# Ten steps of unread products on ones in place of six, with the order of steps and the PSUM banks laid out anew

## The edit

It sets ten steps of products on ones in place of six. The first, of 12 products, and the size of the second stay. The second moves from the middle of the attention stage (behind `key_rows:2.0`) to `turn_second:0`, near the end. Behind `last_dense:3` come three steps, of 4, 2 and 2 products, where there was one of 1. All engines' lists and the bank table are laid out anew, most of all from the attention on; the first three loads are in another order. No arithmetic that is read changes.

```diff
-WARM_UPS = (12, 2, 5, 1, 3, 1,)
+WARM_UPS = (12, 2, 1, 2, 2, 2, 2, 4, 2, 2,)
...
 SCHEDULE = {
     "sync": """
-        load_turned:0 load_qk_weights:0.1 load_qk_weights:0 load_attention_weights:0 load_turned:1 load_tail_weights:0
+        load_qk_weights:0 load_turned:0 load_qk_weights:0.1 load_attention_weights:0 load_turned:1 load_tail_weights:0
...
     "tensor": """
-        key_rows:2.0 warm_up:0.1 turn_maxima:2.1 turn_heads:1.0 project_values:3 key_rows:2.1 turn_first:0
...
-        neighbours:2.4 hidden_r:2.4 hidden_n:2.4 turn_second:0 input_r:2.4 input_z:2.4 input_n:2.4 turn_last:1
-        second_dense:0 hidden_z:3.4 second_sums:0 hidden_r:3.4 warm_up:0.2 neighbours:3.4 warm_up:0.3 hidden_n:3.4
-        turn_second:1 turn_last:2 input_r:3.4 second_dense:1 input_z:3.4 input_n:3.4 last_sums:0 second_sums:1
-        turn_second:2 first_dense:0 second_dense:2 first_dense:0.1 second_sums:2 last_dense:0 last_sums:1 turn_last:3
-        first_dense:1 turn_last:3.1 first_dense:1.1 last_sums:2 last_dense:1 turn_second:3 first_dense:2
-        second_dense:3 first_dense:2.1 second_sums:3 last_dense:2 turn_second:3.1 warm_up:0.4 second_dense:3.1
-        last_sums:3 first_dense:3 second_sums:3.1 first_dense:3.1 last_dense:3 last_sums:3.1 first_dense:3.2
-        first_dense:3.3 last_dense:3.1 warm_up:0.5
+        hidden_z:2.4 hidden_n:2.4 hidden_r:2.4 warm_up:0.1 turn_second:0 input_r:2.4 turn_last:1 second_dense:0
+        input_z:2.4 input_n:2.4 warm_up:0.2 second_sums:0 hidden_r:3.4 warm_up:0.3 hidden_z:3.4 warm_up:0.4
+        neighbours:3.4 hidden_n:3.4 turn_second:1 turn_last:2 input_r:3.4 input_z:3.4 second_dense:1 input_n:3.4
+        last_sums:0 second_sums:1 warm_up:0.5 turn_second:2 first_dense:0 second_dense:2 first_dense:0.1 second_sums:2
+        last_dense:0 last_sums:1 turn_last:3 first_dense:1 turn_last:3.1 first_dense:1.1 last_sums:2 last_dense:1
+        turn_second:3 first_dense:2 second_dense:3 first_dense:2.1 warm_up:0.6 second_sums:3 last_dense:2
+        turn_second:3.1 last_sums:3 second_dense:3.1 first_dense:3 second_sums:3.1 first_dense:3.1 last_dense:3
+        warm_up:0.7 last_sums:3.1 warm_up:0.8 first_dense:3.2 first_dense:3.3 last_dense:3.1 warm_up:0.9
...
 BANKS = (
-    hid:2.1 y3:2 hid:3.1 y3:3 hs:3.1 hid:3.2 warm:0.5
+    d2:3.1 warm:0.7 hs:3.1 hid:3.2 warm:0.9
...
+    z:1.4 hT:1 i:2.4 x2T:1 d2:1 hid:0.1 y3:0 hid:1.1 y3:1 h2:3 warm:0.6 hid:3.1 y3:3 warm:0.8 hid:3.3 y3:3.1
```

More of the change, by code:

```diff
@@ L48 @@
     "sync": """
-        load_turned:0 load_qk_weights:0.1 load_qk_weights:0 load_attention_weights:0 load_turned:1 load_tail_weights:0
-        load_group:0 load_turned:2 load_adj:0 load_gru_weights:0 load_adj:1 load_group:1 load_group:3 load_adj:2
-        load_group:2 load_turned:3 turn_state:0.1 load_adj:3 turn_state:1.1 turn_state:2.1 turn_state:0.2
+        load_qk_weights:0 load_turned:0 load_qk_weights:0.1 load_attention_weights:0 load_turned:1 load_tail_weights:0
+        load_group:0 load_turned:2 load_adj:0 load_gru_weights:0 load_group:1 load_adj:1 load_adj:2 load_group:2
+        load_group:3 load_turned:3 turn_state:0.1 load_adj:3 turn_state:1.1 turn_state:2.1 turn_state:0.2
         turn_state:1.2 turn_state:3.1 turn_state:2.2 turn_state:0.3 turn_state:1.3 turn_state:3.2 turn_state:2.3
@@ L56 @@
     "gpsimd": """
[L57 to L71, removed]
@@ L72 @@
-        inverse_deviation:3.6 inverse_deviation:3.3 last_residual:3.1 inverse_deviation:3.7
+        make_blank:0 make_consts:0 make_blank:0.1 make_one_rows:0 weigh_in_place:0.0 weigh_in_place:0.1
+        without_diagonal:0 first_residual:0 weigh_in_place:0.2 weigh_in_place:0.3 first_residual:1 without_diagonal:1
+        weigh_in_place:1.0 weigh_in_place:1.1 without_diagonal:2 weigh_in_place:1.2 weigh_in_place:1.3
+        inverse_deviation:0 inverse_deviation:0.4 weigh_in_place:2.0 weigh_in_place:2.1 first_residual:2
@@ new lines @@
+        weigh_in_place:2.2 weigh_in_place:2.3 state_low:0.0 inverse_deviation:1 inverse_deviation:1.4
+        inverse_deviation:2 inverse_root_degree:0 state_low:1.0 weigh_in_place:3.0 inverse_deviation:2.4
+        weigh_in_place:3.1 state_low:0.1 state_low:2.0 weigh_in_place:3.2 state_low:1.1 inverse_root_degree:1
+        weigh_in_place:3.3 first_residual:3 state_low:2.1 with_own_state:0 inverse_deviation:3 inverse_deviation:3.4
+        state_low:0.2 state_low:3.0 without_diagonal:3 state_low:1.2 state_low:3.1 state_low:2.2 with_own_state:1
@@ new lines @@
+        state_low:0.3 scale_rows:0 state_low:1.3 with_own_state:2 scale_rows:1 inverse_root_degree:2 state_low:3.2
+        state_low:2.3 state_low:0.4 with_own_state:3 inverse_root_degree:3 scale_rows:2 state_low:1.4 state_low:3.3
+        state_low:2.4 scale_rows:3 inverse_deviation:0.1 state_low:3.4 inverse_deviation:1.1 inverse_deviation:0.2
+        inverse_deviation:2.1 inverse_deviation:1.2 last_residual:0 inverse_deviation:2.2 inverse_deviation:3.1
+        inverse_deviation:0.3 last_residual:1 last_norm:0 last_residual:2 inverse_deviation:3.5 inverse_deviation:1.3
@@ L73 @@
+        last_norm:1 inverse_deviation:3.2 inverse_deviation:2.3 last_norm:2 last_residual:3 inverse_deviation:3.6
+        inverse_deviation:3.3 last_residual:3.1 inverse_deviation:3.7
     """,
     "scalar": """
-        queries:0.0 queries:0.1 values:0 exps:0.0 exps:0.1 queries:1.0 keys:1.0 queries:1.1 exps:0.2 exps:0.3
-        raise_adj:0 keys:1.1 queries:2.0 heads_out:0.0 exps:0.4 exps:0.5 exps:0.6 input_weights:0 keys:2.0
-        input_weights:0.1 exps:0.7 input_weights:0.2 queries:2.1 input_weights:0.3 exps:1.0 exps:1.1 exps:1.2 exps:1.3
@@ L78 @@
[L78 to L107, removed]
@@ L108 @@
-        dense_relu:3.3 squared:3.7
+        queries:0.0 values:0 queries:0.1 exps:0.0 exps:0.1 exps:0.2 queries:1.0 keys:1.0 exps:0.3 raise_adj:0
+        queries:1.1 keys:1.1 keys:2.0 queries:2.0 heads_out:0.0 exps:0.4 exps:0.5 exps:0.6 input_weights:0 exps:0.7
+        raise_adj:1 input_weights:0.1 exps:1.0 input_weights:0.2 exps:1.1 exps:1.2 input_weights:0.3 input_weights:0.4
+        exps:1.3 values:1 raise_adj:2 heads_out:0.1 exps:1.4 exps:1.5 exps:1.6 exps:1.7 attended:0 queries:2.1
+        queries:3.0 attended:0.1 keys:2.1 high_weights:0 norm0:0 keys:3.0 values:2 norm0:0.1 heads_out:1.0 exps:2.0
@@ new lines @@
+        first_state:0 exps:2.1 queries:3.1 exps:2.2 exps:2.3 heads_out:1.1 keys:3.1 exps:2.4 first_state:0.1 exps:2.5
+        exps:2.6 exps:2.7 first_rows_high:0 state_high:0 attended:1 first_rows_high:0.1 raise_adj:3 heads_out:2.0
+        attended:1.1 heads_out:2.1 values:3 norm0:1 first_rows_high:1 attended:2 attended:2.1 sums_high:0
+        first_state:1 norm0:1.1 first_rows_high:1.1 hidden_half:0 first_state:1.1 reset_gate:0 state_high:1 norm0:2
+        update_gate:0 first_rows_high:2 candidate:0 exps:3.0 sums_high:1 exps:3.1 exps:3.2 exps:3.3 first_state:2
@@ new lines @@
+        hidden_half:1 reset_gate:1 norm0:2.1 state_high:0.1 first_rows_high:2.1 first_state:2.1 update_gate:1
+        state_high:2 candidate:1 exps:3.4 exps:3.5 sums_high:2 state_high:1.1 exps:3.6 hidden_half:2 reset_gate:2
+        exps:3.7 heads_out:3.0 sums_high:0.1 update_gate:2 candidate:2 hidden_half:0.1 heads_out:3.1 sums_high:1.1
+        state_high:2.1 reset_gate:0.1 attended:3 update_gate:0.1 attended:3.1 hidden_half:1.1 candidate:0.1
+        reset_gate:1.1 norm0:3 first_rows_high:3 sums_high:2.1 norm0:3.1 first_state:3 state_high:0.2 update_gate:1.1
@@ new lines @@
+        first_rows_high:3.1 first_state:3.1 state_high:3 candidate:1.1 hidden_half:2.1 sums_high:3 reset_gate:2.1
+        state_high:1.2 hidden_half:3 update_gate:2.1 reset_gate:3 candidate:2.1 update_gate:3 sums_high:0.2
+        candidate:3 hidden_half:0.2 state_high:3.1 sums_high:1.2 reset_gate:0.2 state_high:2.2 update_gate:0.2
+        candidate:0.2 hidden_half:1.2 reset_gate:1.2 state_high:0.3 sums_high:3.1 update_gate:1.2 candidate:1.2
+        hidden_half:3.1 reset_gate:3.1 sums_high:2.2 state_high:1.3 update_gate:3.1 hidden_half:2.2 candidate:3.1
@@ new lines @@
+        sums_high:0.3 reset_gate:2.2 hidden_half:0.3 state_high:3.2 update_gate:2.2 candidate:2.2 reset_gate:0.3
+        sums_high:1.3 update_gate:0.3 state_high:2.3 candidate:0.3 hidden_half:1.3 reset_gate:1.3 sums_high:3.2
+        state_high:0.4 update_gate:1.3 hidden_half:3.2 reset_gate:3.2 candidate:1.3 sums_high:2.3 update_gate:3.2
+        hidden_half:2.3 candidate:3.2 state_high:1.4 sums_high:0.4 reset_gate:2.3 state_high:3.3 update_gate:2.3
+        hidden_half:0.4 reset_gate:0.4 candidate:2.3 update_gate:0.4 candidate:0.4 sums_high:1.4 state_high:2.4
@@ new lines @@
+        sums_high:3.3 hidden_half:1.4 reset_gate:1.4 hidden_half:3.3 reset_gate:3.3 update_gate:1.4 sums_high:2.4
+        candidate:1.4 update_gate:3.3 norm1:0 norm1:0.1 candidate:3.3 second_turned:0 hidden_half:2.4 state_high:3.4
+        reset_gate:2.4 update_gate:2.4 candidate:2.4 norm1:1 norm1:1.1 sums_high:3.4 squared:0.2 second_turned:1
```

(110 more changed lines are left out.)

79 lines of the change are left out of this document (29 added, 50 removed).

## What the kernel has to compute

```python
x = layernorm(x + attention(x, adj, Wq, Wk, Wv, Wo, bo))       # 8 heads, bias log(adj + 1e-6)
x = layernorm(x + gated_gnn(x, adj != 0, weight, w_ih, w_hh))  # 5 GRU steps, r, z, n gates
x = layernorm(x + graph_conv(x, adj, W, b))                    # d^-1/2 adj d^-1/2 (x W.T + b)
x = layernorm(x + gin(x, adj, eps, W1, b1, W2, b2))            # relu((adj x + (1+eps) x) W1 + b1) W2 + b2
```

## The kernel as it stood

| what | value |
|---|---|
| time, median of 3 runs | 214.29 us (213.97 to 215.98) |
| the profiled execution: its own time | 215.81 us |
| its span, slowest core (the eight: 210.5 to 213.3) | 213.3 us |
| mean granted TensorE clock, core by core | 0.978, 0.981, 0.994, 0.972, 0.979, 0.992, 0.992, 0.978 |
| busy, share of the span: PE, DVE, ACT, POOL | 91%, 80%, 74%, 46% |
| granted clock, core 0, in 200 to 205 us and in 205 to 210 us | 0.90 and 0.50 |

### One profiled run, no edit

How to read it: one execution, slowest core, us unless ns; L and a number is a source line. 1 busy time by engine, 2 the same in 40 slices (tenths; PEclk the granted TensorE clock), 3 DMA queues, 4 the chain that set the end, 5 groups by cost and what they waited for, 6 DMA issues and landing times.

```text
span 213.3 us, 4982 instructions; the slowest of 8 cores (210.5 to 213.3 us)
## 1 busy us (share of the span) xinstructions
...
## 2 busy tenths in 40 slices
...
DMA packets 20807, 11.40 MB, mean 53 GB/s; under 512 B 17328, under 2 KB 17968, under 8 KB 20784
## 3 DMA queue, kind: packets, MB, share of 16 engines
...
## 4 chain that ended last, share of the span: by engine, by line
DVE 23%; PE 13%; ACT 8%; DMA 7%; issue 5%; POOL 2%; POOLq 0%; DVEq 0%; ACTq 0%; SPq 0%
DMA hn<-h 7%; PE bank L1420 4%; PE bank L1206 4%; DVE bank L1093 3%; DVE bank L1107 3%; DVE hn L1085 2%; DVE hT L1113 2%; DVE kept L1099 2%; DVE x L1122 2%; PE bank L1412 2%; DVE stats L1026 2%; DVE agg L1078 2%; POOL h L672 2%; ACT squares L773 1%; ACT hn L836 1%
## 5 line engine op out<-in xcount | busy, mean ns | idle before, releaser
L1325 PE MATMUL bank<-h,w_hh 128*128 128x512 f16 x180 | 45.4, 379 | 1.1 <-DVE x L1122 0.8
L1325 PE MATMUL bank<-agg,w_in 128*128 128x512 f16 x180 | 45.2, 379 | 0.0
L672 POOL TENSOR_TENSOR h<-hT,h 128x512 f16<-128x512 f32 x20 | 23.2, 1159 | 43.4 <-ACT h L805 43.3
L667 POOL TENSOR_TENSOR e<-e,adj_eps 128x512 f32<-128x512 f32 x16 | 20.4, 1300 | 23.7 <-ACT adj_eps L710 22.2
L615 POOL TENSOR_TENSOR rstd<-var_eps,power 128x2 f32<-128x2 f32 (+1 forms) x23 | 19.4, 842 | 22.3 <-DVE var_eps L1031 21.5
L1325 PEld LDWEIGHTS bank<-h,w_hh 128*128 128x128 f16 x180 | 16.7, 98 | 19.5 <-DVE x L1122 1.0
L1325 PEld LDWEIGHTS bank<-agg,w_in 128*128 128x128 f16 x180 | 16.7, 98 | 17.9 <-issue 1.4
L975 DVE TENSOR_REDUCE maxima<-bank 128x4 f32<-128x512 f32 x32 | 20.4, 685 | 1.0 <-PE bank L1261 0.9
L823 ACT ACTIVATE t_r<-bank,b_half,half_unscale 128x512 f32<-128x512 f32 x20 | 15.5, 783 | 2.7 <-PE bank L1325 2.6
L836 ACT ACTIVATE hn<-bank,w_gru 128x512 f32<-128x512 f32 x20 | 13.5, 682 | 5.2 <-DVE bank L1093 5.2
L817 ACT ACTIVATE bank<-bank,b_half,half_unscale 128x512 f32<-128x512 f32 x20 | 14.8, 750 | 3.1 <-PE bank L1325 3.0
...
## 6 DMA issues: line engine op xcount, KB each, us to landing
...
```

The source lines that it names most:

```text
L667: pool.tensor_tensor(ev, ev, adj_eps[t % PAIR][:], ALU.mult).then_inc(prob_sb[1].sem, 1)
L672: pool.tensor_tensor(h16[t % LANES][:, 1, cols], hT[t][:, cols], h16[t % LANES][:, 0, cols], ALU.subtract).then_inc(hlo_sb[t], 1)
L1325: ins = pe.matmul(dst[:, 0:CW], w(a)[:, cols], state(b), start=(start and n == 0), stop=(stop and n == 2))
```

## Timing with the edit

The edit saved 1.3% of the run time.

| | before | after |
|---|---|---|
| time, median (lowest to highest) | 214.17 us (213.97 to 215.98), 4 runs | 211.96 us (211.72 to 212.03), 4 runs |
| ratio after to before, 95% interval | | 0.9865 (0.9821 to 0.9908) |
| spans of the eight cores in the profiled run | 210.5 to 213.3 us | 208.9 to 209.7 us |
| mean granted clock of the eight cores | 0.972 to 0.994 | 0.995 to 1.000 |
| DVE, PE busy, share of the span | 80%, 91% | 82%, 93% |

The kernel is 1.35% faster. Two things show in the table: no core loses TensorE's clock ahead of the end any more, and the eight cores of the profiled run end within 0.8 us of each other (0.8 to 2.2 us over the four runs), where it was 2.8 us.

The account below looks back on a forecast made before the run. It took a nearly full TensorE up to the last GRU step, then one half group's chain, as the bound. Clock gain 1.55 us, attention saving offset by added products, order zero: 214.3 - 1.5 = 212.8 us, range 211.2 to 215.2 us.

Parts of the forecast that it names:

- the clock in the last waits: Behind `last_dense:3`: products in the waits hold the clock, so slow cores gain 0.63 + 0.92 = 1.55 us.
- room in the waits: Behind `last_dense:3`: four products fit in the first wait of 1.04 us, two in the second of 0.63 us.
- the new order, counted as zero with 1 us either way: All engines' steps and banks: each engine's work stays the same; counted as zero, uncertain by about 1 us either way.
- the tail alone: End of the program: gain can't be much larger, since core 2 holds the clock and still needs 211.6 us.
- the first loads' new order: Start of the kernel: the earlier load of the first weights is hidden behind the 12 opening products.
- two products less in the attention stage: Full attention stretch: taking them out gives about 0.4 us back; products added elsewhere cost about as much.
- The way to the other side: Tail and full stretch: clock falls anyway, first dense layer 0.2 us later, bank waits add 1 us; about 215.3 us.

## Afterwards

### Why the prediction was right, and which term was not

The time fell inside the range and on the side forecast: 214.3 us before, 212.8 us predicted, 211.96 us measured, ratio 0.9865 (0.9821 to 0.9908). The main cause is two gains, and the prediction had only one of them: the clock held at the end, worth 0.5% by itself, and the new order of steps and banks, worth 0.7% by itself, as it all but does away with waits for DMA transposes that had held the slowest core up by 3.6 us. Both together, without the other new products, gave 0.9908 (0.988 to 0.9937).

**Right: the clock in the last waits.** The step was that products in the waits ahead of the last half group's sums and first dense layer keep the granted clock at 1.00, and give back 0.63 + 0.92 us in the two dense layers of the cores that had lost it. After the change those layers take 1.10 and 1.13 us, at a granted clock of 1.00, where core 0 had 1.73 and 2.05 us at 0.50. With the 4 and 2 products put into the old order alone, no core of 80 lost the clock, where about half did before, and the ratio was 0.9948 (0.9918 to 0.9977). That is 1.1 us and not the 1.55 us that one core gets back: cores that had kept the clock but waited long elsewhere then end last, as one did with 3.6 us of waits for the transpose and a span of 212.4 us. The Trainium skill, TensorE: Matmul & The Clock Gate, "What's actually happening", states that the throttled clock is the default and that activity releases it. The traces agree that activity of no use to the result counts: the dense layers ran at 1.00 on every core with the products, and without them at 0.50 on core 0; core 2 kept 1.00 without them.

**Right: room in the waits.** Four products in 1.04 us, two in 0.63 us: they took 1.03 and 0.59 us on the timeline and delayed nothing: from the start of the last sums to that of the first dense layer it is 1.31 us before and after. The two behind everything lie behind the last work of TensorE that is read; no run leaves them out.

**Mis-sized: the new order, counted as zero with 1 us either way.** It was worth more than that 1 us. With the order and the banks of the change and the late products of before, the kernel had a ratio of 0.9928 (0.9882 to 0.9975), about 1.5 us, although a third of the cores still lost the clock. The trace names the wait. In the GRU steps, between 80 and 170 us, TensorE stood idle ahead of neighbour sums, mostly until the DMA transpose of the state had landed, for 1.1 to 3.6 us, differently on each core; after the change for 0.4 us at most. In exchange every core has new waits for VectorE, among them 0.85 us ahead of neighbour sums at about 72 us and 0.82 us at about 75 us. So the rest of a core's time grew by about 1 us, from about 201.6 to 202.5 us; a core with few of the old waits gains little, and the slowest one, with 3.6 us of them, gains 2.7 us. The time is that of the slowest core, and its sources were the start, these waits and the clock: 6.56 + 3.6 + 201.6 + 1.55 us make the 213.3 us of core 0. The prediction read only the end of the program and two stretches of core 0, whose 20 to 60 us were full, and took that for the whole middle; from 20 to 180 us the same core was idle for 6.1 us. It also said that the tail alone could gain little more because core 2 kept the clock and needed 211.6 us: right, and it should have led to the question of what made core 2 long, which was 3.0 us of such waits. The total stayed inside the range partly by luck: the new order gave 1.5 us more than was counted, and the clock 0.4 us less. That the first loads' new order is hidden fits one profile of each kernel: the first projection starts at 6.75 us before and 6.60 us after, in the mean of the eight cores.

**Small and not settled: two products less in the attention stage**, 0.4 us in the prediction. Left out by themselves they gave 0.9968 (0.9925 to 1.0011). They may be a part of what is told above for the new order, which leaves them out too.

**The way to the other side was real, but not taken.** The prediction named a new wait for a bank as what could make the kernel slower. With the late products in the old order and one step of two in a bank still held by an update gate, TensorE stood for 2.8 to 3.2 us on every core and the kernel was slower by 0.9% (0.6% to 1.3%). In the changed kernel no wait ahead of a step of products shows.

That the waits for the transpose are what the new order gains by is read from the traces and not tested by itself, and which of its moves take them away isn't settled. With two waiting sums moved behind one or two products of the same step, their own waits fell to 0.2 us or nothing, yet the time against the kernel without the moves was the same within its interval (0.9927 and 0.9948 to before).
